# Two chained products with a 5120 x 5120 matrix: the first product in K = 32 row tiles with four banks

## The diff under test

The blocks are numbered from 0. From block 3 on each panel of the first product is cut into four groups of 32 rows; each group accumulates in a bank of its own (4 to 7), eight matmuls a panel instead of two. VectorE then adds the four banks with one reduce before it turns y. As all four banks are in use, the first product of a block waits for the sum of the block before it. Adding beta to x is done on GpSimd behind block 1 instead of block 2, as the vectors' tile now shares its place with the new sum. In the order at the end of the program a fifth slot of the last block but one comes ahead of the last block's second product.

```
+    ROWS = 3
-    LATE = [(PREV, 8, 12), (LAST, 0, 8), (PREV, 12, 16), (LAST, 8, 16)]
+    LATE = [(PREV, 8, 13), (LAST, 0, 8), (PREV, 13, 16), (LAST, 8, 16)]
-        vec_sb = sb("vec_sb", [P, 2 * D + 4])
+        y_sum = sb("y_sum", [P, W // 2])
+        vec_sb = y_sum[:, 0:2 * D + 4]
+        def y_part(g):
+            return bank[4 + g][:, 0:W // 2]
...
-                if b == 2:
+                if b == 1:
                     double_x()
...
-                    dve.wait_ge(t_ready, FREE + 12)
+                    dve.wait_ge(t_ready, FREE + 13)
...
-                nc.vector.transpose(y_own[:, 0:WIDTH[b] // 2], y_ps(b)[:, 0:WIDTH[b] // 2]).then_inc(y_turned, 1)
+                if b < ROWS:
+                    nc.vector.transpose(y_own[:, 0:WIDTH[b] // 2], y_ps(b)[:, 0:WIDTH[b] // 2]).then_inc(y_turned, 1)
+                else:
+                    if b > ROWS:
+                        dve.wait_ge(y_turned, b)
+                    else:
+                        dve.wait_ge(x2_ready, NBATCH)
+                    parts = psum[:, 4 * 512:8 * 512].rearrange("p (g c) -> p c g", g=4)[:, 0:W // 2]
+                    nc.vector.tensor_reduce(y_sum[:, :], parts, AXIS.X, ALU.add).then_inc(y_summed, 1)
+                    dve.wait_ge(y_summed, b - ROWS + 1)
+                    nc.vector.transpose(y_own[:, :], y_sum[:, :]).then_inc(y_turned, 1)
...
-                if b >= 2 and s == 0:
+                cols = WIDTH[b] // 2
+                if s == 0 and b > ROWS:
+                    pe.wait_ge(y_summed, b - ROWS)
+                elif s == 0 and b == ROWS:
+                    pe.wait_ge(y_turned, b)
+                elif s == 0 and b >= 2:
                     pe.wait_ge(y_turned, b - 1)
-                cols = WIDTH[b] // 2
                 for t in range(SUP * s, SUP * (s + 1)):
-                    for c in range(2):
-                        mm = pe.matmul(y_ps(b)[D * c:D * (c + 1), 0:cols], e_all[:, t * D:(t + 1) * D],
-                                       panels(b)[:, t, cols * c:cols * (c + 1)], start=(t == 0), stop=(t == NT - 1))
+                    for rows, to in [(slice(0, P), y_ps(b))] if b < ROWS else [(slice(Q * g, Q * (g + 1)), y_part(g)) for g in range(4)]:
+                        for c in range(2):
+                            mm = pe.matmul(to[D * c:D * (c + 1), 0:cols], e_all[rows, t * D:(t + 1) * D],
+                                           panels(b)[rows, t, cols * c:cols * (c + 1)], start=(t == 0), stop=(t == NT - 1))
...
-            product(PREV, 8, 12)
+            product(PREV, 8, 13)
             product(LAST, 0, 8)
-            product(PREV, 12, 16)
+            product(PREV, 13, 16)
```

More of the change, by code:

```diff
@@ L172, in gnn_layer @@
         y_done = sem("y_done")
+        y_summed = sem("y_summed")
         y_turned = sem("y_turned")
```

## The program it belongs to

```
u = par_u[0] * par_u[1] * (diag_u[:, None] * x_u @ W_u) + x_u      # 2048 rows
i = par_i[0] * par_i[1] * (diag_i[:, None] * x_i @ W_i) + x_i      # 3072 rows
e = concatenate([u, i])                                            # 5120 x 64, float32
h = adj @ (adj.T @ e)                                              # adj 5120 x 5120, float32
out = layernorm(h) * gamma + beta + x
return layernorm(x + out)
```

## Where the time went without the edit

| | before |
|---|---|
| time, median of 3 runs | 396.32 us (395.57 to 396.94) |
| profiled execution: time, span | 395.91 us, 394.1 us |
| TensorE matmul busy | 380.8 us (97%) |
| TensorE weight load busy | 253.9 us (64%) |
| VectorE busy | 270.0 us (69%) |
| ScalarE, GpSimd busy | 103.2 us, 86.6 us |
| line 733, first product | 179.0 us, 1,760 records |
| line 778, second product | 181.9 us, 5,120 records |
| chain that ended last, TensorE's share | 81% |
| HBM traffic | 273 GB/s over the span |

### One profiled run, no edit

How to read it: one execution, slowest core, us unless ns; L and a number is a source line. 1 busy time by engine, 2 the same in 40 slices (tenths; PEclk the granted TensorE clock), 3 DMA queues, 4 the chain that set the end, 5 groups by cost and what they waited for, 6 DMA issues and landing times.

```text
span 394.1 us, 15178 instructions
## 1 busy us (share of the span) xinstructions
PE 380.8 (97%) x7046; PEld 253.9 (64%) x7046; DVE 270.0 (69%) x277; ACT 103.2 (26%) x255; POOL 86.6 (22%) x100
## 2 busy tenths in 40 slices
PE   8989999999999999999999999999999999999990
PEld 8868766656666666666666666666666666666770
DVE  5997634765629394765849394855749493999864
ACT  2122210401431350161026014301611350152232
POOL 2300030303079130304031330403041130302022
PEclk9999999999999999999999999999999999999997
DMA  7999999999994988989798988989798988300021
GB/s 233 331 362 367 386 386 385 386 386 387 384 384 153 333 280 271 326 288 331 245 342 275 311 272 288 325 274 320 265 325 276 345 268 286 106 3 3 3 68 67
DMA packets 61300, 108.63 MB, mean 276 GB/s; under 512 B 2219, under 2 KB 15148, under 8 KB 61238
## 3 DMA queue, kind: packets, MB, share of 16 engines
q1 hardware_dynamic: 60928, 107.52, 79.2%
q10 hardware_dynamic: 310, 0.15, 0.1%
HBM read 106.35 MB, written 1.31 MB: 273 GB/s over the span
## 4 chain that ended last, share of the span: by engine, by line
PE 81%; SPq 7%; DVE 5%; DMA 3%; ACT 1%; issue 1%; POOLq 0%; POOL 0%; DVEq 0%
PE psum L778 41%; PE psum L733 38%; SPq L317 6%; DMA ring<-in_adj_dram 3%; DVE ring L565 3%; PE psum L795 1%; DVE turned L565 1%; PE psum L803 1%; ACT y_rep L408 1%; SPq L287 1%; POOLq L55 0%; POOL x_all L374 0%; DVE x_all L638 0%; DVE turned L632 0%; DVE h_sums L673 0%
## 5 line engine op out<-in xcount | busy, mean ns | idle before, releaser
L565 DVE STREAM_TRANSPOSE turned<-ring 128x1280 f32<-128x1280 f32 x140 | 198.4, 1478 | 66.4 <-PE psum L778 65.9
L733 PE MATMUL psum<-ring,e_all 128*64 128x256 f32 (+2 forms) x1760 | 179.0, 361 | 0.7 <-DMA ring<-in_adj_dram 0.6
L778 PE MATMUL psum<-turned,y_rep 32*64 32x320 f32 x4480 | 159.1, 430 | 1.3 <-ACT y_rep L408 1.0
L733 PEld LDWEIGHTS psum<-ring,e_all 128*64 128x64 f32 x1760 | 118.9, 137 | 61.6 <-issue 11.4
L778 PEld LDWEIGHTS psum<-turned,y_rep 32*64 32x64 f32 x4480 | 98.7, 132 | 57.2 <-issue 8.8
L357 POOL TENSOR_TENSOR h_sums<-h_new,h_sums 128x320 f32<-128x320 f32 x72 | 60.4, 872 | 270.6 <-ACT h_new L421 270.6
L408 ACT COPY y_rep<-y_own 32x256 f32<-32x256 f32 (+2 forms) x152 | 59.4, 391 | 91.7 <-DVE y_own L575 89.9
L421 ACT COPY h_new<-psum 128x320 f32<-128x320 f32 x72 | 28.9, 428 | 156.4 <-PE psum L778 137.4
L575 DVE STREAM_TRANSPOSE y_own<-psum 128x256 f32<-128x256 f32 (+2 forms) x11 | 4.6, 418 | 42.5 <-PE psum L733 42.5
L565 DVE STREAM_TRANSPOSE ring<-ring 128x1280 f32<-128x1280 f32 x20 | 28.1, 1473 | 0.1
L778 PE MATMUL psum<-ring,y_rep 32*64 32x320 f32 x640 | 22.8, 430 | 0.1
(11 more groups left out here) (56 smaller groups left out, 78.5 us busy)
## 6 DMA issues: line engine op xcount, KB each, us to landing
ring<-in_adj_dram SPq DMA_DIRECT2D x90, 1024.0 KB, 6.5
ring<-in_adj_dram SPq DMA_DIRECT2D x10, 640.0 KB, 10.3
ring<-in_adj_dram SPq DMA_DIRECT2D x10, 384.0 KB, 7.2
x_all<-in_x_dram SPq DMA_DIRECT2D x5, 256.0 KB, 4.9
out_dram<-x_all SPq DMA_DIRECT2D x2, 384.0 KB, 2.5
out_dram<-x_all SPq DMA_DIRECT2D x2, 256.0 KB, 2.1
ring<-in_constants_dram ACTq DMA_DIRECT2D x1, 96.0 KB, 3.2
ring<-in_weights_dram ACTq DMA_DIRECT2D x1, 32.0 KB, 3.0
```

Of the source, the lines that this page charges most:

```text
L565: nc.vector.transpose(slot(n).rearrange("p (m t i) -> p t m i", i=Q, m=GA), of.rearrange("p t (m j) -> p t m j", j=Q)).then_inc(t_ready, 1)
L733: mm = pe.matmul(y_ps(b)[D * c:D * (c + 1), 0:cols], e_all[:, t * D:(t + 1) * D], panels(b)[:, t, cols * c:cols * (c + 1)], start=(t == 0) ...
L778: mm = pe.matmul(h_ps(b, chunk)[g][D * h:D * (h + 1), 0:PW], y_rep[b % 2][rows, m * D:(m + 1) * D], by_half[rows, i, h], start=(m == 0 and ...
```

## A guess before measuring

TensorE was taken to bound the kernel from 52 to 347 us. Border savings and VectorE's losses summed as 396.3 - 5.8 + 0.6 + 0.4 = 391.5 us; the prediction was 391.6 us, between 389.3 and 398.5.

## On the chip

Slower: a run takes 18.8% more time than it did.

The kernel after the change took 472.51 us (median of 4 runs, 467.87 to 478.65) against 395.97 us before: a ratio of 1.188, 95% interval 1.184 to 1.192. The ratio and its interval compare fast runs alone, which are all four before and three of the four after (467.87, 470.85 and 474.18 us; the fourth, 478.65 us, was over 1.5% above the fastest): by their medians the kernel is 74.9 us slower. The profiled execution took 467.87 us.

The account below looks back on a forecast made before the run.

Parts of the forecast that it names:

- The step that failed: On TensorE, 52 to 347 us: columns streamed stay the same, so only changes of form at borders go, 5.8 us.
- The rival that was named: First product: 32 records a panel at 16.8 ns add 35 us; 14.3 ns ends at 401 us; slower by over 0.3%: 0.18.
- The borders: Between first and second product on TensorE, from the fourth block: 36 borders at 0.16 us, 5.8 us saved.
- VectorE's step, the wait for it and the earlier addition of beta: VectorE's sum, about 1.3 us longer: 0.6 us lost over six blocks, 0.4 us before last second product; earlier beta free.

## Review

### Why the prediction was wrong

The prediction was 391.6 us, between 389.3 and 398.5, with a chance of 0.70 on faster; the kernel took 472.5 us against 396.0 us before.

**Main cause.** Cutting each panel of the first product into four tiles of 32 rows (the row tiles) quadruples the instructions of the first product, from 8 to 32 a panel (matmuls and weight loads as the trace counts them), 7,680 more in all. TensorE receives its instructions as packets of 256 over the DMA engines that also load the matrix, and while the matrix is loaded they come too slowly. The trace of the kernel after shows 55.4 us of TensorE idle behind runs of 256 instructions (0.2 us before), with the wait put down to "issue", and each of the 37 gaps ended 1.1 to 1.6 us behind the landing of an instruction packet. With the matrix loads of blocks 3 to 10 left out the kernel with all its small matmuls took 390.4 us and had no such gap; with the same bytes copied from HBM to HBM, for which TensorE never waited, it took 472.8 us in its profiled execution and had 57.0 us of gaps. The Trainium skill, page Runtime: NRT & Kernel Launch, section Instruction fetch mechanics, says that the stream is refilled in blocks of 16 KiB, 256 instructions, by a DMA queue of the sequencer. The trace agrees on the block (1.39 MB in 85 packets, and 128 matmuls with 128 weight loads between gaps). The same section calls the cost of crossing a block mostly hidden, because dispatch is slower than refill; here that held at 672 instructions in 17.6 us and failed at 1,152, where the gaps were up to 2.8 us, so the measurement decides.

**The step that failed.** The prediction said that the columns streamed stay the same, so that only the change of form at the borders between the two products and VectorE's longer step could move the end. It counted what the array does and left out what has to reach the engine: the supply of instructions was not in the sum. What was missing in it is the 55.4 us of gaps and what they brought with them. Part of the evidence stood in the trace of before: 55 packets of instruction traffic, windows of the first 120 us in which the DMA engines were wholly busy at up to 386 GB/s, and one gap of 0.25 us put down to "issue", 1.2 us behind such a packet, where the prediction saw none. The rate came only with the trace of the kernel after, one packet per 6.2 us under full load. The kernel before needed one per 6.7 us and was already close to the edge.

**The rival that was named.** The prediction's case for a slower kernel put the loss in a floor of dispatch, a least time for each record, and priced it at 401 us. The side was right, the mechanism was not: with the matrix loads left out 32 instructions a panel ran at 13.5 ns each, and the segments became shorter, not longer.

**The borders.** The sum took 0.16 us off each of 36 borders between the products, 5.8 us. The runs bear this out: with the matrix loads left out a segment of first product takes 8.63 us from start to start where it took 8.79 before, with loads and without, and the kernel took 390.4 us where the sum gave 391.5. No kernel with K = 128 was run without the loads, so the 5.6 us against the kernel before may hold a little that the missing loads gave. The Trainium skill, page TensorEngine Tiling (Array Packing), section Key Properties, says that changing the tiling mode drains TensorE; the 0.16 us per border agrees. What the gaps took was more than ten times this gain.

**VectorE's step, the wait for it and the earlier addition of beta.** The prediction took 1.0 us of loss. With everything but the row tiles kept the kernel took 396.5 us, ratio 1.0019 (0.9996 to 1.0042), so between nothing and 1.7 us. The reduce took 1.23 us, as large as estimated (the step grew by 1.3).

**The rest of the 72 us between the spans.** Against the run without the matrix loads, which has the same instructions and the borders' gain, the span grew by 78.2 us (387.9 to 466.1). The gaps are 55.4 us. Seven stretches at a granted clock of 0.50, 23.9 us in all, lay behind gaps, and TensorE worked through nearly all of them, so they cost 11.8 us. Each gap also leaves TensorE to run empty and fill again: 128 records of the first product took 3.71 us behind a gap, where they take 3.45 us from start to start in a full stream, which makes an estimated 9.6 us for 37 gaps. Together that is 76.8 us.

**What stays open.** That any 24 added instructions a panel would do the same was not shown: one run that added some had them removed, in the other each cost 0.13 us in all and the clock fell. Nor was it shown what holds a packet of instructions back under matrix traffic: its own transfer took 1.0 to 1.1 us with the loads at 386 GB/s and 0.9 to 1.5 us with them left out, so the time is lost before the transfer begins.

### What to carry to other kernels

Before splitting matmuls into tiles, count the instructions per microsecond that TensorE will then need, and set them against the DMA traffic of that stage: here one packet of 256 per 6.7 us was supplied beside the matrix loads with one gap of 0.25 us, one per 5.4 us (tiles of 64 rows) cost 7 us in all, and one per 3.9 us (tiles of 32 rows) cost 75 us. Idle time put down to "issue" that begins behind a multiple of 128 matmul records and ends just behind a packet of the instruction queue is the sign of it. Leaving out the loads tells it from slow matmuls, and moving the same bytes elsewhere tells it from waits for the data. In this kernel the row tiles paid only with the matrix loads left out.

### What the runs showed of the hardware that was not expected

The clock fell behind some of the gaps: before its last 10 us the kernel after had seven stretches at 0.50, the 1.2 GHz level, each behind a gap of 2.4 to 2.8 us, where the kernel before had such a stretch only at its end. In the kernel after TensorE stood from 101.3 to 103.7 us and was at work again when the grant dropped, to 0.50 from 105.1 to 108.5 us. Behind the gap of 2.5 us that ended at 129.8 us it stayed at 1.00. Windows of the kernel after:

```profile
101.30:103.70 2.40, 0.00 (x0) 1.00 1.05 382
103.70:104.70 1.00, 0.97 (x40) 1.00 1.05 385
104.70:108.50 3.80, 3.80 (x77) 0.56 0.54 200
108.50:110.60 2.10, 2.10 (x71) 0.99 0.02 9
```

77 records took 3.8 us there, where 71 took 2.1 us behind it. The other surprise is the price of an increment of a semaphore that stands alone in TensorE's program: 0.087 us of idle time each, some six times the 13.5 ns of a small matmul's instruction, and 0.13 us with what the fallen clock (0.632 on average) took.
